# A four-stage transformer sandwich on one core: first-round projection and norms placed within the last two pairs of each attention, masks of 64 columns, context stores issued by GpSimd

### What does this kernel compute?

```python
x = L0_attn_x
x = x + _layernorm(_L0_attn_ref(_layernorm(x), Wq, Wk, Wv, Wo))            # 16 heads of 8, causal
x = x + _layernorm(_L0_ffn_ref(_layernorm(x), gate_w, gate_b, shared_*, experts_*))  # 16 experts, top 2
x = x + _layernorm(_L1_attn_ref(_layernorm(x), W_qkv, b_qkv, W_out, b_out))  # 16 heads of 8, no mask
x = x + _layernorm(_L1_ffn_ref(_layernorm(x), qweights, ...))               # 3 blocks of 2 quantised linears, norm, gelu

def _L0_attn_ref(x, Wq, Wk, Wv, Wo):
    q, k, v = (heads of x @ W.T)
    logits = jnp.einsum('bhqd,bhkd->bhqk', q, k) * Dh ** -0.5
    logits = jnp.where(jnp.triu(ones((T, T)), k=1), -finfo.max, logits)
    attn = _softmax(logits)          # minus the row maximum, exp, over the sum
    return merge(jnp.einsum('bhqk,bhkd->bhqd', attn, v)) @ Wo.T
```

### What does the change do?

- Round 0 of the projection goes into the attention. Its context and reciprocals are loaded on SyncE's queue at pairs 21 to 28, in 8 pieces, into memory that is free by then (`spare`); VectorE multiplies them and takes both norms behind its last maxima; TensorE projects behind the first two steps of pair 30 (numbered from 0), in the banks that the maxima have left; ScalarE takes only the two square roots, within step 3 of pairs 30 and 31, and VectorE normalises all 16 tiles instead of 8. GpSimd adds its half to x ahead of the store of the last pair. Round 1 is loaded at once behind the attention.
- The stores of the context (4 per pair) are issued by GpSimd instead of SyncE, and GpSimd's loop over groups of pairs is unrolled.
- A mask is still two matmuls of a 64-row weight, now each with 64 columns, instead of one of 128 and one of 64: row selection goes into the weights (`corner_eye`), the triangle's corner into the moving side. VectorE makes these constants at the start, and two loads at the start go.
- The loops over the two rounds behind each attention are unrolled.

```diff
-                s.ctx_stored = [signal(f"{name}_ctx_stored{u}", 4 * 16, 16) for u in range(2)]
+                s.ctx_stored = [signal(f"{name}_ctx_stored{u}", 4 * 16) for u in range(2)]
...
-            def __init__(s, name, shuffled, ctxb, denb, bias):
-                s.shuffled, s.ctxb, s.denb, s.bias = shuffled, ctxb, denb, bias
+            def __init__(s, name, shuffled, later, bias):
+                s.shuffled, s.bias = shuffled, bias
+                s.ctxb, s.denb = ([sp, l] for sp, l in zip((spare[:, 0:CH * CW], spare[:, CH * CW:2 * CH * CW]), later))
+                s.ctxn = [spare[:, 2 * CH * CW:3 * CH * CW], flat[2]]
                 s.biased = signal(f"{name}_biased", CH)
-                s.loaded = signal(f"{name}_loaded", 2 * RB * 16)
+                s.loaded = signal(f"{name}_loaded", 2 * CH * 16)
                 s.ctx = signal(f"{name}_ctx", CH)
                 s.done = signal(f"{name}_proj", CH)
                 s.norm = Norm(f"{name}_n")
                 s.added = Residual(f"{name}_add")
 
-        pj1 = Project("pj1", False, flat[0], flat[1], None)
+        pj1 = Project("pj1", False, (flat[0], flat[1]), None)
...
-            def project_load(sp, pj, at, it):
+            def denominators_stored(sp, at, it):
 
                 pairs = RB * H // 2 * (it + 1)
                 for par in range(2):
                     s = at.ctx_stored[par]
                     sp.wait_ge(s.handle, s.at(pairs // 2, 0))
                 sp.wait_ge(at.rec_stored.handle, at.rec_stored.at(pairs // RING, 0))
-                for bb in range(RB):
-                    heads = bass.ds((it * RB + bb) * H, H)
-                    sp.dma_start(pj.ctxb[:, bb * T:(bb + 1) * T], at.ctxT[heads, 0:DH]).then_inc(pj.loaded.handle, 16)
-                    sp.dma_start(pj.denb[:, bb * T:(bb + 1) * T], at.rden[heads].unsqueeze(1).to_broadcast([H, DH, T]))\
+
+            def project_load(sp, pj, at, it, u, side):
+
+                heads = bass.ds((it * RB + u // 2) * H, H)
+                t = slice(u % 2 * CW, (u % 2 + 1) * CW)
+                if side == 0:
+                    sp.dma_start(pj.ctxb[it][:, cols(u)], at.ctxT[heads, 0:DH, t]).then_inc(pj.loaded.handle, 16)
+                else:
+                    sp.dma_start(pj.denb[it][:, cols(u)], at.rden[heads, t].unsqueeze(1).to_broadcast([H, DH, CW]))\
                         .then_inc(pj.loaded.handle, 16)
 
+            def project_load_all(sp, pj, at, it):
+
+                denominators_stored(sp, at, it)
+                for u in range(CH):
+                    for side in range(2):
+                        project_load(sp, pj, at, it, u, side)
+
             def attention_dma(sp, at, parts_stored, pj):
-                def store(it, u):
-                    p = it * RING + u
-                    sp.wait_ge(at.ctx_evac.handle, at.ctx_evac.at(p, 1))
-                    for k in range(4):
-                        par, a = k // 2, k % 2
-                        dst = at.ctxT[bass.ds(p * 2 + a, 1)].rearrange("h d (j q i) -> (h d) q j i", q=2, i=P)[:, par]
-                        sp.dma_start(dst, cst[u % 2][32 * k:32 * k + DH + 1, :].rearrange("r (j i) -> r j i", i=P))\
-                            .then_inc(at.ctx_stored[u % 2].handle, 16)
-
                 sp.wait_ge(parts_stored.handle, parts_stored.at(ROUNDS, 0))
                 load_maxima(sp, at, 0, 0, 0)
-                for it in range(PAIRS // RING - 1):
-                    for u in range(RING):
-                        load_maxima(sp, at, it * RING + u + 1, (u + 1) % RING, (u + 1) % 2)
+                first = PAIRS // 2 + RING + 1
+                for p in range(PAIRS):
+                    it, u = divmod(p, RING)
+                    if p + 1 < PAIRS:
+                        load_maxima(sp, at, p + 1, (u + 1) % RING, (u + 1) % 2)
+                    if p + RING < PAIRS:
                         load_pair(sp, at, it + 1, u)
-                        store(it, u)
-                for u in range(RING):
-                    if u < RING - 1:
-                        load_maxima(sp, at, PAIRS - RING + u + 1, u + 1, (u + 1) % 2)
-                    if u == RING - 1:
-
-                        sp.wait_ge(at.pv_done.handle, at.pv_done.at(PAIRS - 1, TB - 2))
-                        project_load(sp, pj, at, 0)
-                    store(PAIRS // RING - 1, u)
+                    if p == first:
+                        denominators_stored(sp, at, 0)
+                    if first <= p < first + 2 * CH:
+                        project_load(sp, pj, at, 0, *divmod(p - first, 2))
+                sp.wait_ge(at.pv_done.handle, at.pv_done.at(PAIRS - 1, TB))
+                sp.wait_ge(pj.ctx.handle, pj.ctx.at(1, 0))
+                project_load_all(sp, pj, at, 1)
...
+                def store(p):
+
+                    pool.wait_ge(at.ctx_evac.handle, at.ctx_evac.at(p, 1))
+                    for k in range(4):
+                        par, a = k // 2, k % 2
+                        dst = at.ctxT[p * 2 + a].rearrange("d (j q i) -> d q j i", q=2, i=P)[:, par]
+                        pool.dma_start(dst, cst[p % 2][32 * k:32 * k + DH + 1, :].rearrange("r (j i) -> r j i", i=P))\
+                            .then_inc(at.ctx_stored[p % 2].handle, 16)
+
+                for p in range(RING):
+                    stage(p)
                 split_maxima(0, 0)
-                group(0, first=True)
-                with pool.Fori(1, PAIRS // RING - 1) as it:
-                    group(it)
-                group(PAIRS // RING - 1, last=True)
+                for p in range(PAIRS):
+                    it, u = divmod(p, RING)
+                    if p + 1 < PAIRS:
+                        split_maxima(p + 1, (p + 1) % 2)
+                    if p:
+                        store(p - 1)
+                        if p + RING - 1 < PAIRS:
+                            stage(p + RING - 1)
+                    if it and u == 1:
+                        sums_in(it - 1)
+                    if it and u == 3:
+                        reciprocals_out(it - 1)
+                add_branch(pool, pj.norm, pj.added, 0)
+                store(PAIRS - 1)
                 sums_in(PAIRS // RING - 1)
                 reciprocals_out(PAIRS // RING - 1)
...
+            def deviation(act, nm, it):
 
                 act.wait_ge(nm.var_ready.handle, nm.var_ready.at(it, 1))
                 act.activation(sd[:], var[:], ACT.Sqrt, bias=eps_col[:]).then_inc(nm.sd_ready.handle, 1)
+
+            def norm(act, nm, it, src, dst):
+
+                deviation(act, nm, it)
...
+                        if (p, kt) in norms:
+                            deviation(act, norms[p, kt], 0)
...
-            attention_exp(act, at1)
-
-            with act.Fori(0, ROUNDS) as it:
-                norm(act, pj1.norm, it, bank_tile, yl_tile)
-                norm(act, nM, it, lambda j: xr(it, j), xn_tile)
+            attention_exp(act, at1, {(PAIRS - 2, 3): pj1.norm, (PAIRS - 1, 3): nM})
+
+            for it in range(ROUNDS):
+                if it:
+                    norm(act, pj1.norm, it, bank_tile, yl_tile)
+                    norm(act, nM, it, lambda j: xr(it, j), xn_tile)
...
-            dve.tensor_copy(identx[:], swapped[:, CI:CI + P])
-            for s, src in enumerate((consts, swapped)):
-                dve.tensor_copy(masks[:, :, s, :], src[:, CM:CM + 2 * P].rearrange("p (m i) -> p m i", m=2))
+            for a in range(2):
+                r = slice(HP * a, HP * (a + 1))
+                eye = consts[r, CI + HP * a:CI + HP * (a + 1)]
+                for kind, whole, crossing in ((M_QK, HP - 1, 1), (M_KQ, 0, 0)):
+                    tri = consts[r, CM + P * kind + HP * a:CM + P * kind + HP * (a + 1)]
+                    one = eye[:, whole:whole + 1].to_broadcast([HP, HP])
+                    dve.scalar_tensor_tensor(corner[r, kind, :], one, NEG, tri, ALU.mult, ALU.add)
+                    for g in range(2):
+                        own = corner_eye[r, kind, g, g * HP:(g + 1) * HP]
+                        rest = slice(0, HP - 1) if whole else slice(1, HP)
+                        dve.tensor_copy(own[:, rest], eye[:, rest])
+                        dve.memset(own[:, whole:whole + 1], 0.0)
+                        other = corner_eye[r, kind, g, (1 - g) * HP:(2 - g) * HP]
+                        if g == crossing:
+                            dve.tensor_copy(other, one)
+                        else:
+                            dve.memset(other, 0.0)
...
-            def norm(dve, nm, it, src, dst, ready=None):
+            def norm(dve, nm, it, src, dst, ready=None, alone=False):
...
-                for j in range(HALF):
+                for j in range(RT if alone else HALF):
                     dve.tensor_scalar(dst(j), src(j), rstd[:, j:j + 1], nmr[:, j:j + 1], ALU.mult, ALU.add)\
-                        .then_inc(nm.done[0].handle, 1)
+                        .then_inc(nm.done[j // HALF].handle, 1)
...
+            def enter_first(dve, pj, nm):
+
```

(112 more changed lines are left out.)

31 lines of the change are left out of this document (12 added, 19 removed).

### What did one profiled run look like?

The page is one execution under the profiler, slowest core; times in us unless marked ns, Lnnn a source line. Parts: engine busy times, 40 slices in busy tenths (PEclk is TensorE's granted clock), DMA queues, the critical chain, the costliest instruction groups (busy, mean ns, idle before and its releaser), DMA issues.

```text
span 1816.3 us, 37987 instructions
## 1 busy us (share of the span) xinstructions
PE 1497.2 (82%) x14368; PEld 623.5 (34%) x14376; DVE 1337.1 (74%) x1884; ACT 1164.8 (64%) x2355; POOL 170.0 (9%) x416
## 2 busy tenths in 40 slices
PE   3489999999996599549964799999999999956655
PEld 2245555555543344334431122222222222223423
DVE  3758888888870544664458899999999999626766
ACT  4338877877774322522231599999999999944343
POOL 4300100100010000210002000000000000000000
PEclk9669999999996699868986799999999999987878
DMA  4321111111112100040004011111110101030000
GB/s 97 137 73 39 39 37 36 39 38 37 37 25 53 47 1 1 10 70 25 0 0 68 12 25 31 26 30 29 27 31 25 33 24 33 8 86 12 24 0 23
DMA packets 104495, 62.99 MB, mean 35 GB/s; under 512 B 69600, under 2 KB 85168, under 8 KB 104336
## 3 DMA queue, kind: packets, MB, share of 16 engines
q1 hardware_dynamic: 100976, 57.46, 13.5%
q0 software_dynamic: 1616, 1.89, 0.4%
q10 hardware_dynamic: 1744, 1.45, 0.4%
HBM read 40.03 MB, written 19.92 MB: 33 GB/s over the span
## 4 chain that ended last, share of the span: by engine, by line
PE 52%; ACT 24%; DVE 13%; issue 7%; DMA 1%; ACTq 0%; SPq 0%; DVEq 0%; POOL 0%; POOLq 0%
ACT Pr L677 20%; PE bank L1156 15%; PE bank L1134 10%; PE bank L1285 4%; PE wide L1271 3%; PE bank L1271 3%; PE wide L1102 3%; DVE negm L901 3%; DVE st L818 2%; ACT cst L685 2%; DVE qk L884 2%; PE wide L1049 2%; PE bank L1083 1%; PE wide L1083 1%; DVE yl L836 1%
## 5 line engine op out<-in xcount | busy, mean ns | idle before, releaser
L901 DVE TENSOR_REDUCE negm<-wide 128x1 f32<-128x1024 f32 (+3 forms) x896 | 945.3, 1105 | 116.5 <-PE wide L1083 91.7
L677 ACT ACTIVATE Pr<-bank 128x512 f32<-128x512 f32 (+3 forms) x1792 | 893.9, 553 | 121.5 <-PE bank L1083 57.3
L1156 PE MATMUL bank<-Pr,Vop 128*32 128x256 f32 (+1 forms) x6912 | 549.6, 378 | 27.3 <-ACT cst L685 26.6
L1102 PE MATMUL wide<-Kop,Qop 48*128 48x512 bf16 (+3 forms) x1792 | 528.5, 373 | 47.3 <-DVE negm L901 39.9
L1134 PE MATMUL bank<-Qop,Kop 51*128 51x512 bf16 (+3 forms) x1984 | 542.7, 344 | 12.4 <-issue 6.7
L1134 PEld LDWEIGHTS bank<-Qop,Kop 51*128 51x128 bf16 x1984 | 139.4, 94 | 337.3 <-ACT Pr L677 261.5
L1156 PEld LDWEIGHTS bank<-Pr,Vop 128*32 128x32 f32 x6912 | 142.6, 108 | 273.9 <-ACT Pr L677 124.6
L1102 PEld LDWEIGHTS wide<-Kop,Qop 48*128 48x128 bf16 x1792 | 118.7, 94 | 91.3 <-DVE negm L901 66.4
L1049 PE MATMUL wide<-ident,xn 128*128 128x128 f32 x128 | 30.5, 424 | 106.5 <-DVE xn L836 106.5
L1083 PE MATMUL wide<-masks,identb 64*128 64x128 bf16 (+1 forms) x512 | 102.7, 210 | 0.0
L1083 PE MATMUL bank<-masks,identb 64*128 64x128 bf16 (+1 forms) x512 | 102.6, 207 | 0.0
(11 more groups left out here) (212 smaller groups left out, 1592.0 us busy)
## 6 DMA issues: line engine op xcount, KB each, us to landing
ctxT<-cst SPq DMA_DIRECT2D x256, 18.0 KB
scr_0q<-parts SPq DMA_DIRECT2D x4, 768.0 KB, 3.9
scr_0k<-parts SPq DMA_DIRECT2D x4, 768.0 KB, 5.3
Qop<-scr_0q SPq DMA_DIRECT2D x64, 48.0 KB
Kop<-scr_0k SPq DMA_DIRECT2D x64, 48.0 KB
scr_1q<-parts SPq DMA_DIRECT2D x64, 48.0 KB, 2.2
scr_1k<-parts SPq DMA_DIRECT2D x64, 48.0 KB, 2.3
Qop<-scr_1q SPq DMA_DIRECT2D x64, 48.0 KB
```

The costliest lines, as they stand in the source:

```text
L677: act.activation(by_head(Pr[kt % 4])[:, a, c:c + n], at.bank[e][:, 0:n], ACT.Exp)\
L901: dve.tensor_reduce(negm[u % 2][:, heads[0]:heads[-1] + 1, qt], src, AX.X, ALU.max, negate=True)\
L1102: last = pe.matmul(w[:, 0:m], Qop[u][rows, tok(qt)], Kop[u][rows, c:c + m], start=True, stop=not diag)
L1156: last = pe.matmul(pv[32 * k:32 * k + 32, lo * P:hi * P], Vop[u][:, kt, a, :], by_head(Pr[kt % 4])[:, a, c:c + (hi - lo) * P], start=kt == ...
```

### How fast was the old version?

| | |
|---|---|
| median of 3 runs | 1822.01 us (1819.58 to 1829.63) |
| profiled execution, its own time and span | 1817.88 us, span 1816.3 us |
| busy PE / DVE / ACT / POOL, share of span | 82% / 74% / 64% / 9% |
| chain that ended last | PE 52%, ACT 24%, DVE 13%, issue 7%, DMA 1% |
| mask matmuls (L1083) | 2048: 102.7 + 102.6 + 100.6 + 100.5 us |
| projection of one round behind the first attention (L1073), 16 matmuls | 3.77 us |
| stores of the context (`ctxT<-cst`) | 256, queue of SyncE, 18.0 KB each |
| table of 40 slices, PE | 3489999999996599549964799999999999956655 |
| the same, DVE | 3758888888870544664458899999999999626766 |
| the same, PEclk | 9669999999996699868986799999999999987878 |

### What was predicted before the run?

TensorE was taken to pace the first attention, and one serial chain to hold up everything behind each attention. The terms 13 + 67.9 - 5 - 10.2 - 7 - 2 = 57 us gained gave 1765 us, with a range of 1740 to 1792 us.

### What happened to the run time?

New time over old: 0.967, so faster.

The changed kernel took 1765.32 us (median of 4 runs, 1762.52 to 1766.75) beside 1825.62 us for the kernel before (4 runs). The ratio is 0.967, with a 95% interval of 0.9642 to 0.9698. The profiled execution took 1766.75 us, its span is 1764.9 us: 51.4 us less than the span before.

A forecast was written before the change was run, and what follows sets the result against it.

The forecast's parts named there:

- Main cause: Behind each attention, the serial chain of 32.4 and 35.5 us fits beside the last two pairs: together 67.9 us can go.
- Masks: First attention: masks go from 192 columns to 128, saving about 0.41 us a pair, 13 us over 32 pairs.
- Stores on GpSimd: In every pair: GpSimd's stores have most of a pair's time, so they should hide; no cost in the sum.
- The feared slowing of every pair: Stores issued by GpSimd delay every pair: 1.5 us over 64 pairs eats 96 us, time 1861 us; chance of slower 0.04.
- The square roots: Between exponentials in the last two pairs: two table loads of 1.28 us per root, 5.1 us an attention, 10.2 us lost.
- GpSimd's part of x: Last pair: four stores precede GpSimd's half of x, so ScalarE waits for the second variance; 5 and 2 us lost.
- Projection within the pair: Last two pairs: the 16 projection matmuls on TensorE cost 3 us in the first attention and 2 in the second.
- Constants: Setting up the new constants at the start costs about 2 us.

### Why the total of the prediction was right, and its price of the square roots wrong

The forecast was 1765 us from 1822 us; the change brought 1765.3 us, ratio 0.967. The sum behind it was 57 us. The medians taken side by side differ by 60.3 us (1825.6 and 1765.3), and the two profiled executions by 51.4 us, since that of the kernel before was a quick one (1817.9 us). That the total came out to the microsecond is partly luck: the last two pairs of each attention and the masks were misjudged by 18 us together, and larger gaps and stretches that the sum didn't hold made up some 13 of them.

**Main cause: right.** The serial chain behind each attention (stores, sums, reciprocals, projection, two norms) left the path for the first half of the tiles, as it had room beside the last two pairs. From the last copy of the context to VectorE's first step of the next stage it took 44.6 and 43.4 us, and takes 7.6 and 7.6 us now: 72.8 us gained. 67.9 us had been counted, up to the first transposes alone. Those run faster too: 16 took 3.86 us behind the wait, at a granted clock of 0.50, and 2.38 us where TensorE comes straight from its work (0.81 on average over that stretch). With masks and stores changed but the chain left in its place, the kernel took 1817.9 us, ratio 0.9945; with all of it the ratio is 0.967. So the move, with the loops over the rounds unrolled, is worth 2.75% of 1822 us, about 50 us net (49.0 us between the two profiled spans), and the rest of the change about 10 us by the medians.

**Masks: right in kind, too large.** 13 us was expected, by giving a third of the masks' 8.9% of the chain back. A pair of the first attention went from 13.93 to 13.62 us, so 32 pairs give 10 us at most, and the 29 pairs before the last two gave 9.0 us. With the old masks put back, a pair took 13.93 us and the kernel 1773.1 us instead of 1765.3. The term came out too large because the time of these matmuls doesn't go by columns: one of 128 columns took 224 ns and one of 64 took 195 ns, so a third fewer columns shortened the two of a mask by far less than a third. How that saving shares out between the chain and what runs beside it wasn't tried.

**Stores on GpSimd: right, free.** Four stores take it 2.2 us per pair, and the second attention's pair took 18.450 us before and 18.453 us after. In the first attention, with the new stores and the old masks, it took 13.927 us, and 13.929 us before. The feared slowing of every pair didn't come.

**The square roots: the step that failed.** They were priced at two table loads each, 10.2 us for four. With the roots replaced by plain copies, which need no load, the last two pairs took 31.5 instead of 40.9 us in the first attention and 40.5 instead of 62.7 us in the second. By these two traces the roots cost 9.4 + 22.2 = 31.6 us, three times the estimate; by the medians of the two kernels, 24.6 us (with the copies, its single times lay between 1729 and 1748 us). The loads were sized rightly: 1.28 + 0.31 + 1.28 us of ScalarE for load, root and load. What was missed is what the wait for them does to TensorE's granted clock. At the first root of the second attention TensorE waited 2.5 us; its clock was 1.00 before and fell to 0.50 (1.2 of 2.4 GHz), and stayed there for the 46 us left of the attention, though TensorE had work nearly all the time. At the second root it waited 0.8 us only, as at half clock it was itself the slower engine. In the first attention a wait of 2.1 us was followed by the same fall, and with the copies the clock was 1.00 there. Two roots put alone into the second attention of the kernel before made its last two pairs 22.4 us longer and the kernel 1.07% slower. Ten useless transposes in each of the second attention's last two pairs left waits of 1.3 us, kept the clock at 1.00 and gave back 17.2 of the 22.2 us; the other 5.0 us are the two detours of ScalarE themselves.

The Trainium skill, on the page "ScalarE: Activation LUTs" in the section "Table sets: the hidden batching unit", advises taking all exponentials together and then all square roots, counts two loads for the change from one to the other, and says that cheap functions such as copy are in every set. The traces agree: each root among the exponentials brought one load before it and one behind it, the copy none. The Trainium skill, on the page "TensorE: Matmul & The Clock Gate" in the section "What's actually happening", says that the clock has two levels and follows how busy the engine was lately. The granted clock here shows the same two levels, 0.50 and 1.00. How busy the profile records TensorE doesn't tell the level by itself: it was busy for 45.2 of the last 46 us at 0.50, and for 490.4 of the first 500 us of the same attention at 1.00.

**GpSimd's part of x: didn't count.** 7 us were set aside for ScalarE waiting on the second variance, as GpSimd issues four stores ahead of its half of x. GpSimd did issue its four stores first (555.8 to 558.0 us) and end its half of x at 561.0 us, but the variance was ready at 562.9 us and ScalarE came to it at 565.1 us, in the second attention at 1575.5 and 1579.1 us. The pair had become longer in the meantime through the low clock, so ScalarE came late itself. With the roots as copies the pair was short again, and ScalarE did wait for the variance, 1.4 us in the first attention and 0.5 us in the second: the wait exists, at a quarter of its estimate.

**Projection within the pair: right only in sum.** 3 us were expected in the first attention and 2 us in the second. With the copies in place of the roots, the last two pairs were 0.1 us and 4.6 us longer than before, waits for the variance included. The 0.1 us flatters, as the kernel before had a fall of the clock of its own there. **Constants:** 2 us expected. The stretch up to the first pair's copy was 0.2 us longer in the two profiled executions, but in kernels with these same constants it took from 137.6 to 138.8 us, and 136.7 us with the old masks put back, so the cost is between 0 and 2 us.

Timeline of GpSimd and VectorE in the last pair of the first attention of the changed kernel, on which the account of GpSimd's part rests: stores, reciprocals of a group, half of x; then the variance and what waits for the root.

```profile
555.82 2.16 POOL L571 DMA_DIRECT2D ctxT<-cst  x4 [19.78 <-ACT cst L694]
557.94 0.60 POOL L563 DMA_DIRECT2D rden<-rec  x1
558.52 2.52 POOL L599 TENSOR_TENSOR x<-x,yl 128x512 f32<-128x512 f32 x2
```

```profile
562.70 0.17 DVE L855 SCALAR_TENSOR_TENSOR var<-mdif,v 128x16 f32<-128x16 f32 x1
566.75 0.25 DVE L857 RECIPROCAL rstd<-sd 128x16 f32<-128x16 f32 x1 [3.88 <-ACT sd L647]
```

**Where the forecast's balance came from.** The last two pairs of both attentions cost 36.3 us more (9.5 + 26.8), where 22.2 had been set aside (5 for projection, 10.2 for roots, 7 for the variance): 14 us short. The masks were 4 us short. Against that, the gaps gave 5 us more than counted, the constants 2 us less, and two stretches that the sum didn't hold gave 3.3 us (from the gate to the second attention) and 3.0 us (the last stage). The 3.0 us say little: with nothing changed behind the second attention, only two roots added within it, that last stretch came out 5.4 us shorter than before. The 3.3 us aren't from masks or stores, as with these alone the time between the two attentions was 466.8 us, and 466.4 before. They come with the move or with the unrolled loops over the rounds; the two weren't tried apart.

**Open:** why the clock also falls in the last pairs of the first attention with no root near. Before, it was 0.50 from 545 to 555 us, and the longest waits of TensorE ahead of the fall were 0.5 and 0.6 us; with masks and stores changed alone, it fell twice, and the last two pairs took 37.0 us instead of 31.3. So a root isn't needed for a fall there, and how much of the 9.5 us lost is the roots' doing depends on what one compares with. With projection in pair 30 and copies for roots it dipped early in pair 30 only (0.81 to 0.85) and was 1.00 through pair 31.

### What carries over to other kernels?

A serial chain behind a long stage can move into the stage's tail where one engine has run out of work and the inputs are ready early: here it was worth 50 us of 1822 us net. Price whatever the moved work puts on the tail's pacing engine by the wait that it forces on TensorE as well, as here one pause of 2.5 us, with 46 us of work still to come in a stage that had run at full clock, cost about 17 us on top of the detours themselves. Keep functions of another table out of a stream of exponentials, or give TensorE something to do meanwhile, which was tried in the second attention alone.

### What did the runs show of the hardware that was not expected?

TensorE's granted clock, at 1.00 through 29 pairs of the second attention, fell to 0.50 behind one wait of 2.4 to 2.5 us, with the projection and the norms beside it and without them, and didn't come back in the 46 us to the end of the attention. It rose within the sixteen transposes that followed (0.83 on average over their first 2.2 us). In the first attention a wait of 2.1 us did the same, but there the clock of the kernel before also fell behind waits of no more than 0.6 us, and came back within the attention. At half clock two exponentials of ScalarE come every 1.97 us, since it waits 0.89 us for TensorE each time; at full clock six of them took 3.29 us, 1.10 us for two. With 1.31 us of transposes at the front of the wait, leaving 1.26 us idle, the clock didn't fall in either pair.
